# Attention with a mixture of experts: score products in pairs of heads, half of the rotation moved to ScalarE and GpSimd

## The diff under test

Every insertion of other work into the score products now stands behind an odd head. From batch 2 on, the swapped half of the rotation is no longer one VectorE operation (add the bias, multiply by the sines): ScalarE adds the bias and GpSimd multiplies by the sines. The zeros written to the pairs' buffer are issued a step later. In the last batch the gate is computed before the wait for the positions, and what only later batches need is left out. Three filler products stand before the second expert's transposes.

```diff
@@ split_rope (GpSimd from batch 1)
             engine.wait_ge(qk_ev, b + 1)
             engine.wait_ge(qs_ev, b + 1)
+            if b >= 2:
+                ops.tensor_tensor(rot2[:], rot2[:], C[:, C_SIN:C_SIN + T].unsqueeze(1).to_broadcast([128, 2, T]), ALU.mult
+                                  ).then_inc(turned, 1)
+                engine.wait_ge(turned, b - 1)
             ops.tensor_tensor(rope[:], rot1[:], rot2[:], ALU.add).then_inc(rope_ok, 1)
@@ sync
-                if 4 <= s <= 7:
+                if 5 <= s <= 8:
...
@@ tensor: places between the heads
-                    if h == 1 and live(s - 1):
+                    if h == at(s, 3, 1) and live(s - 1):
                         values(s - 1, 3)
...
-                    if h == 3 and live(s - 2):
+                    if h == at(s, 5, 3) and live(s - 2):
                         router(s - 2)
...
-                    if h == 4 and live(s + 1):
+                    if h == 5 and live(s + 1):
                         project_v(s + 1)
-                    if h == at(s, 6, 5) and live(s - 2):
+                    if h == 5 and s == BATCHES - 1:
                         positions(s - 2)
-                    if h == at(s, 6, 5) and live(s):
+                    if h == at(s, 7, 5) and live(s):
                         values(s, 0)
-                    if h == 8 and live(s - 1) and s < BATCHES - 1:
-                        o_transpose(s - 1)
-                    if h == at(s, 8, 10) and live(s):
-                        values(s, 1)
-                    if h == at(s, 10, 5) and live(s - 1):
-                        on_transpose(s - 1)
+                    if h == 7 and live(s - 2) and s < BATCHES - 1:
+                        positions(s - 2)
                     if h == 9 and live(s + 1):
                         max_transpose(0, s + 1)
-                    if h == at(s, 12, 7) and live(s - 1):
+                    if h == 9 and live(s - 1) and s < BATCHES - 1:
+                        o_transpose(s - 1)
+                    if h == at(s, 11, 10) and live(s):
+                        values(s, 1)
+                    if h == at(s, 11, 5) and live(s - 1):
+                        on_transpose(s - 1)
+                    if h == at(s, 13, 7) and live(s - 1):
                         project_out(s - 1)
...
-                    if h == 14 and live(s + 3):
+                    if h == 13 and live(s + 3):
                         pe.wait_ge(mT_ok, 2 * (s + 1) + 1)
...
@@ tensor: experts
                 if e == 0:
+                    spin(bank[0], 3)
                     gather(1)
@@ scalar
+            def bias_swapped(b):
+                act.wait_ge(qs_ps, b + 1)
+                atleast(act, rope_ok, b)
+                for n in range(2):
+                    i = fn(rot2[:, n], psB[:, T * n:T * n + T], ACT.Identity, bias=W[:, W_BIAS + 2 + n:W_BIAS + 3 + n])
+                i.then_inc(qs_ev, 1)
...
+                    if h == 1 and s >= 0 and live(s + 2):
+                        bias_swapped(s + 2)
...
@@ vector: place
-                dve.wait_ge(pos_ok, b + 1)
                 dve.wait_ge(e2_ok, b + 1)
                 dve.wait_ge(pay_ok, b + 1)
+                if b == BATCHES - 1:
+                    link(V.tensor_scalar(den[:], e2[:], 1.0, None, ALU.add))
+                    link(V.reciprocal(pay[:, p, 0, :, D:D + 1], den[:].unsqueeze(2)))
+                    V.tensor_tensor(pay[:, p, 1, :, D], pay[:, p, 0, :, D], e2[:], ALU.mult)
+                dve.wait_ge(pos_ok, b + 1)
...
+                if b == BATCHES - 1:
+                    link(V.tensor_reduce(slot[:], hit[:], axis=AX.X, op=ALU.add))
+                    V.tensor_scalar(over[:], slot[:], float(CAPACITY), float(NOWHERE), ALU.is_ge, ALU.mult)
+                    link(V.scalar_tensor_tensor(out=base[:], in0=besti[:, :, 0:TOPK], scalar=float(CAPACITY), in1=slot[:],
+                                                op0=ALU.mult, op1=ALU.add))
+                    V.tensor_tensor(dest[:, p], base[:], over[:], ALU.add).then_inc(slot_ok, 1)
+                    return
@@ vector: places between the heads
-                    if h == 0 and s >= 0 and live(s + 2):
-                        rotate_swapped(s + 2, psB)
-                    if h == 3 and live(s - 2):
+                    if h == at(s, 5, 3) and live(s - 2):
                         choose(s - 2)
...
-                    if h == 5 and live(s - 2):
+                    if h == at(s, 7, 5) and live(s - 2):
                         place(s - 2)
...
-                    if h == 7 and live(s - 1) and s < BATCHES - 1:
+                    if h == 9 and live(s - 1) and s < BATCHES - 1:
                         normalise(s - 1)
-                    if h == at(s, 12, 9) and live(s - 1):
+                    if h == at(s, 13, 9) and live(s - 1):
                         norm2_stats(s - 1)
```

More of the change, by code:

```diff
@@ L188, in build @@
         stats1_ok, rstd1_ok, shift1_ok, xn1_ok = (sem(n) for n in ("stats1_ok", "rstd1_ok", "shift1_ok", "xn1_ok"))
+        turned = sem("turned")
         whi_ok, wparts_ok, xhi_ok, xparts_ok = (sem(n) for n in ("whi_ok", "wparts_ok", "xhi_ok", "xparts_ok"))
@@ L349, in _ @@
                     sp.dma_start(
-                        pairs[0:PAIRS, :].rearrange("(p r) d -> p r d", r=PER_PART)[:, n * (s - 4):n * (s - 4) + n],
+                        pairs[0:PAIRS, :].rearrange("(p r) d -> p r d", r=PER_PART)[:, n * (s - 5):n * (s - 5) + n],
                         blank[:, 0:1, 0:D].to_broadcast([128, n, D])).then_inc(pairs_set, 16)
@@ L830, in _ @@
                         norm2(s - 2)
+                    if h == 1 and s >= 0 and live(s + 2):
+                        bias_swapped(s + 2)
                     if h == 1 and live(s - 2):
                         copy_xn2(s - 2)
-                    if h == 2 and live(s):
+                    if h == at(s, 3, 2) and live(s):
                         copy_max(1, s)
@@ L836, in _ @@
                         copy_o(s - 1)
-                    if h == 4 and live(s + 1):
+                    if h == 5 and live(s + 1):
                         copy_v(s + 1)
-                    if h == at(s, 4, 3) and live(s - 2):
+                    if h == at(s, 6, 3) and live(s - 2):
                         exp_gap(s - 2)
@@ L843, in _ @@
                         norm1(7)
-                    if h == at(s, 6, 4) and live(s - 2):
+                    if h == at(s, 7, 4) and live(s - 2):
                         second_rows(s - 2)
-                    if h == 10 and live(s - 1) and s < BATCHES - 1:
+                    if h == 11 and live(s - 1) and s < BATCHES - 1:
                         copy_on(s - 1)
```

## The program it belongs to

```python
x = x + attention(layernorm(x))      # 8 batches x 256 tokens x 128, 16 heads of 8
#   q = rope(xn @ Wq.T + bq), k = rope(xn @ Wk.T + bk), v = xn @ Wv.T + bv
#   rope(z) = z * cos + rotate_half(z) * sin
#   softmax(q k^T / sqrt(8)) v, then @ Wo.T + bo
x = x + moe(layernorm(x))            # 8 experts of 128 -> 512 -> 128, the best 2 of each token
#   logits = xf @ w_router; gate = normalised softmax of the best 2
#   posk = place of the token in its expert's list; kept if posk < 384
#   y = sum over 2 of gate * (relu(rows @ w1 + b1) @ w2 + b2)
```

## Baseline

| what | value |
|---|---|
| median of 3 runs | 236.28 us (235.9 to 236.37) |
| profiled execution, its own time | 236.45 us |
| its span in the trace | 234.6 us |
| busy in the span: TensorE, VectorE, GpSimd, ScalarE | 90%, 74%, 55%, 55% |
| mean granted clock of TensorE | 0.971 |
| chain that ended last: TensorE, VectorE, DMA | 64%, 11%, 7% |
| TensorE's waits for the maxima's DMA before a step's first scores | 1.8 us of weight loads in 2 waits |
| VectorE, last batch: from the sum of the slots to the end of the placing | 167.92 to 169.15 us |
| TensorE's wait for the second expert's rows | 0.95 us, to 178.69 us |

### Its profile

One profiled execution on the slowest core, in us unless ns is written; L12 is line 12 of the kernel. 1 busy time (PEld: TensorE's weight loads), 2 busy tenths in 40 slices (PEclk: granted clock), 3 DMA queues, 4 the chain that ended last, 5 costly groups with the idle time before them and its releaser, 6 DMA issues.

```text
span 234.6 us, 5269 instructions
## 1 busy us (share of the span) xinstructions
PE 211.3 (90%) x1800; PEld 146.7 (63%) x1806; DVE 173.4 (74%) x502; ACT 128.2 (55%) x272; POOL 130.1 (55%) x212
## 2 busy tenths in 40 slices
PE   7899988999999999998998989999897999999134
PEld 2455664666656757665655656555366999999022
DVE  5888897889999999998997992465542577775043
ACT  7343677677677776965777778672231244431001
POOL 5768677450837847847546073543562665675400
PEclk9999999999999999999999999999998899999857
DMA  6424173606427228249252041210007210111196
GB/s 219 109 76 145 54 274 102 165 9 187 126 72 228 71 72 225 74 118 276 77 178 87 6 135 42 75 38 23 4 0 205 81 57 34 36 59 47 36 333 201
DMA packets 28603, 25.58 MB, mean 109 GB/s; under 512 B 3443, under 2 KB 23945, under 8 KB 28576
## 3 DMA queue, kind: packets, MB, share of 16 engines
q1 hardware_dynamic: 24384, 18.27, 27.0%
q0 software_dynamic: 2240, 4.97, 6.1%
q10 hardware_dynamic: 1952, 1.99, 2.6%
HBM read 10.56 MB, written 8.64 MB: 82 GB/s over the span
## 4 chain that ended last, share of the span: by engine, by line
PE 64%; DVE 11%; DMA 7%; issue 6%; ACT 5%; POOL 4%; SPq 2%; POOLq 0%; DVEq 0%; ACTq 0%
PE bank L438 12%; PE bank L475 8%; PE bank L702 8%; PE bank L385 7%; DVE negmax L950 6%; PE bank L443 3%; PE bank L688 2%; PE bank L684 2%; POOL rows L1242 2%; PE bank L685 2%; PE bank L399 2%; DMA QK<-mT 2%; DMA P<-pairs 2%; PE bank L401 2%; ACT P L734 2%
## 5 line engine op out<-in xcount | busy, mean ns | idle before, releaser
L734 ACT ACTIVATE P<-bank 128x512 f32<-128x512 f32 x128 | 71.8, 593 | 29.1 <-PE bank L438 27.6
L950 DVE TENSOR_REDUCE negmax<-bank 128x2 f32<-128x512 f32 x128 | 82.3, 683 | 6.8 <-PE bank L443 6.3
L438 PE MATMUL bank<-QK 64*128 64x256 f32 x256 | 53.3, 314 | 3.4 <-ACT P L734 1.3
L443 PE MATMUL bank<-QK 62*128 62x256 f32 x256 | 53.0, 315 | 0.1
L438 PEld LDWEIGHTS bank<-QK 64*128 64x128 f32 x256 | 35.6, 185 | 22.3 <-issue 10.9
L1242 POOL DMA_INDIRECT rows<-pay,dest x32 | 32.1, 1003 | 21.7 <-issue 10.5
L443 PEld LDWEIGHTS bank<-QK 62*128 62x128 f32 x256 | 35.3, 185 | 3.5 <-issue 1.8
L475 PE MATMUL bank<-P,VA 128*32 128x256 f32 x512 | 34.3, 385 | 0.5 <-ACT P L734 0.4
L1352 POOL DMA_INDIRECT pairs<-P,token x24 | 23.5, 978 | 11.8 <-issue 4.9
L385 PE MATMUL bank<-idle 128*128 128x512 bf16 x76 | 23.4, 420 | 1.5 <-DVE one L1024 1.2
L702 PE MATMUL bank<-w2s,P 128*128 128x128 f32 x192 | 23.3, 276 | 0.1
(11 more groups left out here) (155 smaller groups left out, 362.8 us busy)
## 6 DMA issues: line engine op xcount, KB each, us to landing
QK<-parts SPq DMA_DIRECT2D x48, 128.0 KB
w1s<-w SPq DMA_DIRECT2D x8, 256.0 KB, 4.7
w2s<-w SPq DMA_DIRECT2D x8, 256.0 KB, 5.1
pairs<-blank SPq DMA_DIRECT2D x4, 512.0 KB
QK<-rows SPq DMA_DIRECT2D x9, 195.0 KB, 3.9
rows<-blank POOLq DMA_DIRECT2D x2, 780.0 KB, 4.6
xin<-x SPq DMA_DIRECT2D x8, 128.0 KB, 3.8
P<-pairs SPq DMA_DIRECT2D x4, 256.0 KB, 5.1
```

Source lines behind the costliest of these rows:

```text
L438: return mm(score_ps[h % 2][:, T * t:T * t + T], q[head_rows(b), h, 1, 128 * t:128 * t + 128], q[head_rows(b), h, 0, :], start=True, stop= ...
L443: return mm(max_bank(b * HEADS + h)[:, T * t:T * t + T], q[used, h, 0, 128 * t:128 * t + 128], q[used, h, 1, :], start=True, stop=True)
L734: fn(P[:, h % 8], score_ps[h % 2][:], ACT.Exp, scale=float(HD) ** -0.5).then_inc(prob_ok, 1)
L950: V.tensor_reduce(negmax[:, h // HALF, :, h % HALF], max_bank(g)[:].rearrange("p (t k) -> p t k", t=TILES), axis=AX.X, op=ALU.max, negate= ...
```

## Expected

Prediction: a chain of waits mostly through TensorE, with VectorE's maxima behind it, ends a step; 2.0 (steps) + 1.5 (fillers) + 0.4 (placing), about 3.9 us off 236.28, gives 232.4 us, range 229.3 to 235.4.

## On the chip

Run time went up by 3.0%.

The change made the kernel slower: 243.55 us against 236.19 us before, a ratio of 1.0303 with a 95% interval of 1.0257 to 1.0349. (The ratios compare undisturbed runs; medians can hold a few others.)

A forecast was written before the change was run, and what follows sets the result against it.

The forecast's parts named there:

- the longer rotation stands on a loop to the maxima's DMA: Middle steps: GpSimd's added 1.27 us sines product precedes split and six moves (4.45 us of queue), behind which maxima are issued.
- the loop eats most of the gain but leaves 0.3 us net in each of six steps: Middle steps: the loop takes most of what VectorE and TensorE give, leaving about 2 us gained over six steps.
- VectorE's 5.7 us and two interruptions fewer per step on TensorE: Six steps: VectorE sheds two 477 ns biased rotations per step, 5.7 us in all; TensorE's score products lose two interruptions.
- zeros issued a step later help: Middle steps: zeros moved out of the step with the weight loads help a little; no separate size given.
- three fillers hold the clock, 1.5 us: Second expert, behind the steps: fillers in TensorE's wait hold the clock; about ten products at 0.32 instead of 0.17 us.
- the last placing loses about 0.4 us: Before the last scatter: 1.23 us of small VectorE operations gets about 0.4 us shorter.
- The strongest way to the other side: GpSimd's later split and scatters delay maxima 1.3 us or more in steps 2 to 5, fillers fail: 238.3 us; slower 0.10.

## Looking back

### Why the prediction was wrong

The main cause of the measured outcome is the move of half the rotation to ScalarE and GpSimd. With that undone alone, and everything else of the change kept, the kernel took 236.76 us, 1.0033 of before, where the change took 243.55 us, 1.0303. Added alone to the kernel before, it gave 1.0146. A good part of it acts through the DMA of the maxima, for which the next step's first scores wait: two kernels with the change, both with the marks of the chosen experts taken from PSUM, that differ only in whether the maxima are issued behind all moves of the step or behind half of them measured 1.0359 and 1.0203, 3.7 us apart.

- **That the longer rotation stands on a loop to the maxima's DMA: right.** The chain of waits shows it in step 0: bias at 33.17 us, sines 34.16, sum and split to 38.97, six moves to 43.05, maxima issued at 43.09, first scores at 47.67 us, where before they began at 45.04. TensorE's weight loads wait 8.2 us for this DMA after, 1.8 us before.
- **That the loop eats most of the gain but leaves 0.3 us net in each of six steps: wrong, and this is the step that failed.** The steps lose 8.98 us by the start of step 7, and 1.12 us with the rotation undone. The step set some 1.3 us more on this loop against relief on TensorE and VectorE, as if both lay on the path that ends a step. It had itself read that the maxima landed just as the next step began. In the trace before, TensorE already waited for this DMA at 60.01 and 109.10 us, so there a delay passes straight into the step. The relief did not bring the DMA forward: in step 4 the maxima were issued 12.92 us behind the first scores (98.67 to 111.59 us), before 11.76 us (92.29 to 104.05). A product of 1.28 us on GpSimd that does nothing useful, in each of six steps, with the rotation on VectorE, cost 3.9 us by the medians (236.76 to 240.62 us), 3.1 by the ratios. The rest of the 6.4 us goes with ScalarE's part and the later start behind it; that was not tried alone.
- **That VectorE's 5.7 us and two interruptions fewer per step on TensorE are worth time: wrong.** VectorE's idle time before the maxima, nearly all of it for TensorE, rose from 6.8 to 17.9 us in all. With the rotation back on VectorE and the new places kept, the first scores of step 7 came 1.12 us later than before in its trace, not earlier. VectorE had been busy 16.21 of 17 us, and less work on it did not shorten the steps, whose starts waited for the DMA.
- **That zeros issued a step later help: not seen.** They were not tried alone, and the DMA of the maxima is waited for even in steps without them.
- **That three fillers hold the clock, 1.5 us: right.** The granted clock was 0.62 and 0.52 in the second expert before and is 1.00 after; the stretch from its transposes to its second layer takes 4.08 us instead of 5.62. With the rotation alone moved, without the fillers and the shorter last placing, the clock fell again, to 0.60 between 186 and 190 us. Fillers and placing were not tried apart.
- **That the last placing loses about 0.4 us: right.** From the sum of the slots to the slots' end it takes 177.98 - 177.30 = 0.68 us instead of 1.23, counting the end of the last operation that the scatter needs. Little of it is seen in the time: from the first scores of step 7 to there it is 29.00 us, before 29.15.
- **The strongest way to the other side named this delay of the maxima**, at 238.3 us, and had it in steps 2 to 5 with the fillers failing. It came in steps 0 to 5, with the fillers working, and was larger.

What stays open is which wait ends the steps with scatters once the DMA doesn't. With the maxima issued between the halves of the moves, steps 0 and 1 were nearly as fast as before, and step 2 still took 17.55 us against 16.32. The chain there passes through VectorE's maxima, choosing and placing. With VectorE's stalled operation freed as well, the measured time was the same (1.0203 against 1.0218), though the trace from the start of step 2 to that of step 6 was 66.90 us instead of 69.43. So a share of this stall in the loss is possible and not shown. The granted clock adds to the doubt: it was 0.50 from 30 to 42 us in the trace with both edits, and with the order alone it fell to 0.50 in step 6, which took 17.08 us against 15.41 in the kernel after.

### What to carry to other kernels

Before work goes from a full engine to an emptier one, follow the result to whoever waits for it, through the queue as well: the transfer that matters here was ready at 40.28 us and stood behind six others until 43.09. Busy shares of about 95% on two engines did not tell what would end a step after the change, and some 5 us of relief on one came back as its idle time. A dummy product of the same size on the receiving engine prices one part of such a move.

### What the runs showed of the hardware that was not expected

A VectorE comparison of 128x32 elements took 0.19 us in one trace and 1.26 us in another. In the long case it ran from 105.80 to 107.06 us beside a GpSimd subtraction from 105.72 to 107.01, both reading two tiles in SBUF. Made as four comparisons with the logits in PSUM, it took 0.62 us beside the same kind of GpSimd operation (105.56 to 106.18, the split from 105.49 to 106.77), and did not wait for its end. The Trainium skill, "SBUF — State Buffer", section "Who interferes with whom", says that a VectorE instruction with two SBUF inputs contends with a GpSimd instruction that reads SBUF; the traces agree, with 1.26 against 0.19 us.

The maxima's DMA, 16 KB behind six moves of 128 KB, landed 4.53 us after its issue in step 0, with two loads of biases (16 and 512 KB) issued right behind it.

Two traces show the granted clock falling to 0.50 in the middle of the steps, each time after TensorE had waited: with the other order of the queue it was busy 1.13 us of the 2 us from 131 to 133 us, and with the idle product on GpSimd 1.12 us of the 2 us from 62 to 64 us. In the kernel after it was busy for less, 0.35 us of the 2 us from 46 to 48 us, and the clock stayed at 1.00. What decides between them no run here shows.
